# Loads on other queues, ScalarE's table load ahead of its work, and new orders of issue in a fused two-layer graph network

### What is the reference?

```python
# x: (32, 256, 128), adj: (32, 256, 256) of 0 and 1
h = maximum(layernorm(x), 0)
hW = h @ W                                     # layer 1
e = leaky_relu(hW @ (a1 + a2), 0.2)            # one logit per node
att = softmax(where(adj > 0, e[:, :, None], NEG), axis=2)
x = x + elu(att @ hW)
h = maximum(layernorm(x), 0)                   # layer 2
xc = transpose(h)                              # channels first
c = relu(bn1(conv1d(xc, conv1_w)))             # 1 tap
c = bn2(conv1d(c, conv2_w, pad=8))             # 17 taps
x_conv = transpose(relu(c + xc))
s = h @ w_se.T + b_se                          # 3 features
A = exp(-squared_distance(s, s)) * adj
msg = relu(h @ w_msg.T + b_msg)
x_nmp = A @ msg
gi = concat(x_conv, x_nmp) @ w_ih.T + b_ih
gh = h @ w_hh.T + b_hh
r, z = sigmoid(gi_r + gh_r), sigmoid(gi_z + gh_z)
n = tanh(gi_n + r * gh_n)
x = x + (1 - z) * n + z * h
```

### Which lines change?

SyncE's queue takes over five loads from ScalarE's (attention weights, the last graph's adjacency, a bias, and the hidden and input weights of the GRU cell), ScalarE's takes over the small `mid` weights, and SyncE's order is new: conv2's weights stand ahead of the second pair's adjacency. The call `table()`, a small exponential, moves from the middle of ScalarE's order to the place right behind its load issues. In conv2's parts the waits are issued only where a stage, or a group of weights, is met first. `hidden_whole` waits for `hTH_ready` in place of `hT_full`. The orders of TensorE, ScalarE, VectorE and GpSimd are new. The helper `spare` gets another form, and a helper `warm_up` is added; neither is called. No product and no element-wise operation is added or left out.

```diff
@@ -338,11 +338,15 @@
 
             load_x(0)
             load_adj(0)
+            sp.dma_start(att_sb[:, :], att).then_inc(att_loaded, 16)
+            load_conv2(0)
             load_x(2)
+            load_conv2(1)
             load_adj(2)
-            sp.dma_start(mid_raw[:, :], mid).then_inc(mid_loaded, 16)
-            load_conv2(0)
-            load_conv2(1)
+            load_adj(3)
+            sp.dma_start(b_ms[:, :], ms_bias.partition_broadcast(128)).then_inc(ms_bias_loaded, 16)
+            sp.dma_start(hh_raw[:, :, :], hh).then_inc(hh_loaded, 16)
+            sp.dma_start(ih_raw[:, :, :], ih).then_inc(ih_loaded, 16)
             for q in range(GRAPHS):
                 t, c = tokens(q)
@@ -417,11 +421,11 @@
                 pool.tensor_scalar(has[:, t, 1, b], counts[:, t, 0, b], float(N), -1.0, ALU.is_lt,
                                    ALU.mult).then_inc(kinds_ready, 1)
 
+            pads()
             constants()
             rstd(0, var0, var0_ready, rstd0, rstd0_ready)
+            rstd(1, var0, var0_ready, rstd0, rstd0_ready)
             attention_vector()
-            rstd(1, var0, var0_ready, rstd0, rstd0_ready)
-            pads()
             row_kinds(0)
             row_kinds(1)
             rstd(2, var0, var0_ready, rstd0, rstd0_ready)
@@ -442,10 +446,14 @@
                 pe.matmul(result, wL, mH, start=False, stop=False, skip_group_check=shared)
                 return pe.matmul(result, wH, mL, start=False, stop=stop, skip_group_check=shared)
 
-            def spare(free, n):
+            def spare(n):
 
                 for _ in range(n):
-                    pe.matmul(free[:, 0:128], ident[:, :], ident[:, :], start=True, stop=True)
+                    pe.matmul(P_hT[0][:, 0:128], ident[:, :], ident[:, :], start=True, stop=True)
+
+            def warm_up(n):
+                pe.wait_ge(ident_ready, 1)
+                spare(n)
 
             def attention_weights():
                 pe.wait_ge(a_bc_ready, 1)
@@ -549,6 +557,8 @@
             PARTS = [(TAPS + a if a < SUMS else TAPS - 1, 0, a) for a in [SUMS] + list(range(SUMS))]
             COMMON = len(PARTS)
             PARTS += [(k, 1 + k % 2, k // 2) for k in range(TAPS)]
+            GROUPS = [group_of(k) for k, _, _ in PARTS]
+            FIRSTS = [n for n in range(len(PARTS)) if GROUPS[n] not in GROUPS[:n]]
 
             def part(t, n):
                 k, source, a = PARTS[n]
@@ -560,17 +570,19 @@
 
             def common_high(t, n0, n1):
 
-                pe.wait_ge(oddH_ready, t + 1)
+                if n0 == 0:
+                    pe.wait_ge(oddH_ready, t + 1)
                 for n in range(n0, n1):
                     k, result, mH, mL = part(t, n)
-                    if t == 0:
+                    if t == 0 and n in FIRSTS:
                         pe.wait_ge(w2_low, group_of(k) + 1)
                     pe.matmul(result, w2H[:, k, :], mH, start=(n == 0), stop=False)
                     pe.matmul(result, w2L[:, k, :], mH, start=False, stop=False)
 
             def common_low(t, n0, n1):
 
-                pe.wait_ge(oddL_ready, t + 1)
+                if n0 == 0:
+                    pe.wait_ge(oddL_ready, t + 1)
                 for n in range(n0, n1):
                     k, result, mH, mL = part(t, n)
                     last = pe.matmul(result, w2H[:, k, :], mL, start=False, stop=(n + 1 == COMMON))
@@ -579,12 +591,12 @@
 
             def conv2_parts(t, n0, n1):
 
-                pe.wait_ge(diffL_ready, t + 1)
                 if n0 == COMMON:
+                    pe.wait_ge(diffL_ready, t + 1)
                     pe.wait_ge(*[(hT_ready, 1), (xcp_ready, 2)][t])
                 for n in range(n0, n1):
                     k, result, mH, mL = part(t, n)
-                    if t == 0:
+                    if t == 0 and n in FIRSTS:
                         pe.wait_ge(w2_low, group_of(k) + 1)
                     last = passes(result, w2H[:, k, :], w2L[:, k, :], mH, mL, n == COMMON, n + 1 == len(PARTS), k % 2 == 1)
                 if n1 == len(PARTS):
@@ -653,23 +665,23 @@
 
             degrees(0)
             attention_weights()
+            neighbours(0)
             degrees(1)
-            neighbours(0)
+            project(0)
+            neighbours(1)
+            project(1)
             degrees(2)
-            neighbours(1)
-            project(0)
             degrees(3)
-            project(1)
             neighbours(2)
+            project(2)
             hidden_state(0)
-            project(2)
             hidden_state(1)
+            residual(0)
             conv1(0)
+            conv1(1)
             messages(0)
-            conv1(1)
+            hidden(0, 0)
             messages(1)
-            residual(0)
-            hidden(0, 0)
             common_high(0, 0, 1)
             common_high(0, 1, 2)
             common_high(0, 2, 3)
@@ -679,115 +691,115 @@
             common_high(0, 6, 7)
...
-            conv2_parts(1, 24, 25)
             residual(1)
-            conv2_parts(1, 25, 26)
+            hidden(1, 1)
+            hidden(1, 0)
+            nmp_gate(1, 1)
+            conv_gate_high(2, 1)
+            conv_gate_low(2, 1)
             hidden(1, 2)
-            hidden(1, 0)
+            conv_gate_high(3, 1)
+            conv_gate_low(3, 1)
             nmp_gate(1, 0)
-            nmp_gate(1, 2)
-            conv_gate_high(2, 2)
             conv_gate_high(2, 0)
             conv_gate_low(2, 0)
             conv_gate_high(3, 0)
+            conv_gate_low(3, 0)
+            nmp_gate(1, 2)
+            conv_gate_high(2, 2)
             conv_gate_low(2, 2)
-            conv_gate_low(3, 0)
             conv_gate_high(3, 2)
             conv_gate_low(3, 2)
-            hidden(1, 1)
-            nmp_gate(1, 1)
-            conv_gate_high(2, 1)
-            conv_gate_low(2, 1)
-            conv_gate_high(3, 1)
-            conv_gate_low(3, 1)
 
         @block.scalar
         def _(act):
@@ -799,11 +811,7 @@
                 t, b = blocks(1)
                 act.dma_start(x_sb[:, t, b], x[1]).then_inc(x_loaded[1], 16)
                 act.dma_start(adjT_sb[:, 0, 1], adjT[1]).then_inc(adj_loaded[1], 16)
-                act.dma_start(att_sb[:, :], att).then_inc(att_loaded, 16)
-                act.dma_start(adjT_sb[:, 1, 1], adjT[3]).then_inc(adj_loaded[3], 16)
-                act.dma_start(b_ms[:, :], ms_bias.partition_broadcast(128)).then_inc(ms_bias_loaded, 16)
-                act.dma_start(hh_raw[:, :, :], hh).then_inc(hh_loaded, 16)
-                act.dma_start(ih_raw[:, :, :], ih).then_inc(ih_loaded, 16)
+                act.dma_start(mid_raw[:, :], mid).then_inc(mid_loaded, 16)
 
             def table():
 
@@ -887,7 +895,7 @@
 
             def hidden_whole(u):
                 t, c = columns(u)
-                act.wait_ge(hT_full, u + 1)
+                act.wait_ge(hTH_ready, u + 1)
                 act.activation(hT[:, t, c], P_hT[u][:, c], ACT.Relu).then_inc(hT_ready, 1)
 
             def residual(t):
@@ -966,84 +974,84 @@
 
 
             loads()
+            table()
+            front(0)
+            w1_weights()
+            row_counts(0)
+            front(1)
             attention_weights()
-            row_counts(0)
-            front(0)
-            front(1)
+            sums_out(0)
             row_counts(1)
-            sums_out(0)
             weights(0)
+            far_part(0)
             weights(1)
             sums_out(1)
-            far_part(0)
-            row_counts(2)
-            normalise(2, x_sb, rstd0, shift0, shift0_ready, n0, n0_ready[2])
             far_part(1)
             elu(0)
+            normalise(2, x_sb, rstd0, shift0, shift0_ready, n0, n0_ready[2])
+            elu(1)
+            front(2)
             conv2_high(0)
-            w1_weights()
+            row_counts(2)
             hh_weights()
             row_counts(3)
-            elu(1)
-            table()
-            front(2)
+            weights(2)
+            sums_out(2)
+            sums_out(3)
             conv2_high(1)
-            sums_out(2)
-            weights(2)
-            sums_out(3)
+            far_part(2)
+            hidden_high(0)
+            hidden_high(1)
             hidden_whole(0)
-            hidden_high(0)
-            far_part(2)
             hidden_whole(1)
-            hidden_high(1)
             conv2_high(2)
+            conv2_high(3)
...
-            residual(1)
             new_hidden(1)
+            update_gate(2)
+            update_gate(3)
             reset_gate(2)
             reset_gate(3)
             new_state(2)
-            update_gate(2)
-            update_gate(3)
             new_state(3)
 
         @block.vector
@@ -1356,136 +1364,136 @@
                 dve.scalar_tensor_tensor(x2T[:, t, c], gated_change[:, t, c], -0.5, base[:, c], ALU.mult, ALU.add).then_inc(x2T_ready, 1)
 
 
+            statistics(0, x_sb, st0)
+            moments(0, st0, mv0)
+            variance(0, mv0, var0, var0_ready)
+            statistics(1, x_sb, st0)
```

(271 more changed lines are left out.)

22 lines of the change are left out of this document (2 added, 20 removed).

### What does the profiler show before the change?

How to read it: one execution, slowest core, us unless ns; L and a number is a source line. 1 busy time by engine, 2 the same in 40 slices (tenths; PEclk the granted TensorE clock), 3 DMA queues, 4 the chain that set the end, 5 groups by cost and what they waited for, 6 DMA issues and landing times.

```text
span 78.6 us, 1680 instructions; the slowest of 8 cores (77.0 to 78.6 us)
## 1 busy us (share of the span) xinstructions
PE 57.4 (73%) x363; PEld 52.6 (67%) x363; DVE 55.5 (71%) x200; ACT 42.2 (54%) x103; POOL 14.9 (19%) x45
## 2 busy tenths in 40 slices
PE   0003173799119998999999899999999999999000
PEld 0003062799018996799999797898899999887000
DVE  1064285977999849998978698994038954788960
ACT  0000047259983754796995983849367425393500
POOL 3030175462055970000047000000000000000000
PEclk9999999999975559999999999999999999999996
DMA  0898989700000000000000000000000000000303
GB/s 0 179 263 243 297 220 339 284 20 0 4 0 0 0 4 4 0 8 0 0 0 0 8 0 0 0 0 0 0 8 4 0 0 0 4 0 8 133 11 123
DMA packets 2602, 4.26 MB, mean 54 GB/s; under 512 B 288, under 2 KB 1568, under 8 KB 2592
## 3 DMA queue, kind: packets, MB, share of 16 engines
q1 hardware_dynamic: 1584, 2.69, 11.4%
q10 hardware_dynamic: 1008, 1.45, 6.3%
HBM read 3.62 MB, written 0.52 MB: 53 GB/s over the span
## 4 chain that ended last, share of the span: by engine, by line
PE 63%; DMA 9%; DVE 9%; issue 8%; ACT 4%; SPq 1%; ACTq 1%; DVEq 1%
DMA x_sb<-tokens 9%; PE bank L441 9%; PE bank L442 8%; PE bank L443 8%; PE bank L473 5%; PE bank L568 3%; PE bank L569 3%; PE bank L576 3%; PE bank L492 2%; PE bank L649 2%; PE bank L485 2%; PE bank L529 2%; ACT n L822 2%; PE bank L634 2%; PE bank L641 2%
## 5 line engine op out<-in xcount | busy, mean ns | idle before, releaser
L441 PE MATMUL bank<-diffH,w2H 128*128 128x256 f32 x34 | 9.9, 293 | 0.0
L401 POOL TENSOR_TENSOR rstd<-var,minus_half 128x2 f32<-128x2 f32 (+1 forms) x6 | 6.4, 1069 | 17.1 <-DVE var L1084 17.1
L442 PE MATMUL bank<-diffH,w2L 128*128 128x256 f32 x34 | 9.6, 283 | 0.0
L443 PE MATMUL bank<-diffL,w2H 128*128 128x256 f32 x34 | 9.6, 282 | 0.0
L460 PE MATMUL bank<-maskT 128*128 128x2 f32 x16 | 3.9, 345 | 7.2 <-DVE maskT L1062 7.2
L460 PEld LDWEIGHTS bank<-maskT 128*128 128x128 f32 x16 | 3.8, 327 | 7.1 <-issue 7.1
L795 ACT ACT_TABLE_LOAD x1 | 1.3, 1283 | 10.9 <-PE bank L452 10.9
L441 PEld LDWEIGHTS bank<-diffH,w2H 128*128 128x128 f32 x34 | 6.4, 188 | 0.4 <-issue 0.2
L473 PE MATMUL bank<-maskT,h0H 128*128 128x258 f32 x8 | 3.0, 470 | 5.1 <-ACT h0H L829 5.1
L442 PEld LDWEIGHTS bank<-diffH,w2L 128*128 128x128 f32 x34 | 6.4, 189 | 0.0
L443 PEld LDWEIGHTS bank<-diffL,w2H 128*128 128x128 f32 x34 | 6.4, 189 | 0.0
(11 more groups left out here) (163 smaller groups left out, 194.2 us busy)
## 6 DMA issues: line engine op xcount, KB each, us to landing
w_raw<-conv SPq DMA_DIRECT2D x1, 576.0 KB, 12.7
adjT_sb<-adjT ACTq DMA_DIRECT2D x2, 256.0 KB, 6.7
adjT_sb<-adjT SPq DMA_DIRECT2D x2, 256.0 KB, 6.5
w_raw<-conv SPq DMA_DIRECT2D x1, 512.0 KB, 11.0
out<-c SPq DMA_DIRECT2D x4, 128.0 KB, 1.9
ih_raw<-ih ACTq DMA_DIRECT2D x1, 384.0 KB, 12.8
x_sb<-tokens SPq DMA_DIRECT2D x1, 256.0 KB, 7.2
hh_raw<-hh ACTq DMA_DIRECT2D x1, 192.0 KB, 11.9
```

The costliest lines, as they stand in the source:

```text
L401: pool.tensor_tensor(result[:, t, b], var[:, t, b], minus_half[:, b], ALU.pow).then_inc(ready, 1)
L441: pe.matmul(result, wH, mH, start=start, stop=False, skip_group_check=shared)
L442: pe.matmul(result, wL, mH, start=False, stop=False, skip_group_check=shared)
L443: return pe.matmul(result, wH, mL, start=False, stop=stop, skip_group_check=shared)
```

### How fast was the old version?

| | |
|---|---|
| time, median of 3 | 80.28 us (80.04 to 80.89) |
| the profiled execution's own time | 80.15 us |
| span of its slowest core | 78.6 us (cores 77.0 to 78.6) |
| TensorE busy | 57.4 us (73%) |
| TensorE weight loads busy | 52.6 us (67%) |
| VectorE busy | 55.5 us (71%) |
| ScalarE busy | 42.2 us (54%) |
| GpSimd busy | 14.9 us (19%) |
| HBM read, written | 3.62 MB, 0.52 MB |

### Faster or slower?

Run time went down by 2.8%.

| | before | after |
|---|---|---|
| time, median | 80.27 us (80.04 to 80.89) | 78.14 us (77.74 to 78.44) |
| ratio, with its 95% interval | | 0.972 (0.965 to 0.979) |
| the same two kernels in a second set of runs | 80.47 us | 78.61 us, ratio 0.977 (0.971 to 0.982) |
| spans of the 8 cores | 77.0 to 78.6 us | 75.5 to 76.6 us |

What follows compares the result with a forecast made beforehand. TensorE, full from about 33 us, was taken to bound the kernel, ahead of that a VectorE and ScalarE chain it waits for; 80.3 - 2.7 - 0.3 + 0.5 = 77.8 us, between 75.2 and 80.4.

Steps and rivals of the forecast that it cites:

- main term: Ahead of conv2: of the 3.5 us by which the first neighbour product comes earlier, 2.7 us is gained when conv2 begins.
- The early chain: VectorE and ScalarE ahead of the first neighbour product: statistics' wait and table load leave, product at 9.5 us, 3.5 us earlier.
- The step that failed: Between first neighbour product and conv2: despite full VectorE at 20 to 24 us, 2.7 us is kept and passes to the end.
- the two early waits: Ahead of the first neighbour product: VectorE's wait for the third token load, and ScalarE's 1.28 us table load; removal gives 3.5 us.
- Fewer waits and the last gate: From conv2 to the end: fewer waits there and the new last gate are worth 0.3 us.
- The clock: TensorE ahead of conv2: a thinner stretch of work may take half clock into conv2, costing 0.5 us.
- The way to the other side: One long load queue: late adjacency and hidden weights stall ScalarE, conv2 begins at half clock, 82 us; slower given 0.15.

### Why the time came near the forecast while its main term failed

The forecast was 77.8 us, with a gain of 2.7 us ahead of conv2, 0.3 us for fewer waits and the new last gate, and 0.5 us lost to TensorE's clock. Measured were 78.14 us, but the gain lies elsewhere, and the near total is luck: 2.6 us too much ahead of conv2 stands against 1.2 us too little behind it and 0.5 us for the clock that were not lost.

- **The main cause of the gain** is the order of work in the conv2 stretch and the choice of the last gate (the gate of the GRU cell whose products TensorE does last). From conv2's first product to TensorE's last the kernel took 39.52 us before and 38.70 us after (mean of the 8 cores), from there to VectorE's last operation 3.45 and 2.80 us. These 0.82 and 0.65 us are 1.47 of the 1.66 us by which the mean span fell. With only the last gate put back the second stretch was 3.45 us again, and the kernel took 79.40 us in place of 78.14 (78.61 in a second set). That the order of work gave most of the 0.82 us is inferred: the removed waits gave 0.13 to 0.15 us of it, net, and the last gate 0.10 us, and the old order was not put back by itself.
- **The early chain**: that the statistics' wait and the table load would leave the chain, and the first neighbour product come some 3.5 us earlier, was right in kind and 2.86 us in size (12.75 to 9.89 us, mean; the forecast was 9.5 us, from 13.07 us on the slowest core). On the slowest core 0.51 us of it went to a wait for the `mid` weights ahead of the degree counts; on the other seven that product does not wait.
- **The step that failed** is that 2.7 us of this would be kept when conv2 begins. Kept were 0.10 us (32.41 to 32.31 us); in a second profile of the same kernel conv2 began 0.20 us later than before (32.61 us). VectorE, full between 20 and 24 us in both kernels, now does the second pair's scores, low parts and shares first, so that the first pair's layer-2 normalisation starts 0.96 us later than before. What came last, though, was TensorE: on all 8 cores the first pair's transposes start right behind the second pair's projection, 1.2 us after unit 0 is normalised, and from the second pair's masks (20.41 us on the slowest core) to conv2 TensorE stands still for only 0.8 to 1.3 us, at half clock most of the way. With the two early waits taken off the kernel before and nothing else, the first neighbour product came 1.89 us earlier and conv2 0.32 us, as VectorE then stood 1.82 us for the attention vector (1.28 before) and 0.63 us for conv2's weights (mean). With the first pair put ahead again, its transposes came 2.2 us earlier, and conv2 1.16 us later: TensorE had to do the second pair's projection, the messages and the hidden products without a break from 28.98 to 34.20 us (slowest core), almost all at half clock. So behind the early waits stand the next waits of VectorE and TensorE's work at half clock, and taking off one shows the next. How much each would give with the others gone was not tried.
- **Fewer waits and the last gate**, sized at 0.3 us, were the mis-sized term: with the order of the products 1.47 us. The waits are a small part of it. With them put back the conv2 stretch grew by 0.13 and 0.15 us in two runs, with gaps among the first products (0.19 us from start to start in place of 0.12), partly given back at a later wait for ScalarE that they absorb. The largest single place of the new order is the second pair's transposes, which start 0.58 us behind the start of the product ahead of them before and 0.30 us after (mean of the 8 cores). The forecast took "the products are unchanged" to mean that their stretch is unchanged. In the profile TensorE's idle time in that stretch fell only from 0.29 to 0.01 us (mean); the rest of the 0.82 us lies in the starts of products that overlap, and doesn't show as idle.
- **The clock**: the forecast added 0.5 us for half clock that reaches into conv2. Full clock did come later, at 28.96 us against 28.02 (mean), but on every core ahead of conv2's first product, so no such cost reached conv2's products.
- **The way to the other side**, ScalarE standing at the hidden weights on the one long queue, did not come about: in after ScalarE's longest wait for a load behind its first work was 0.96 us, and that was for a load of its own short queue.

Left open: the timed gain is 2.1 us in one set of runs and 1.9 in the other, that of the mean span 1.66 us (1.31 with the second profile of after). The time is that of the slowest core, and the cores of before lie further apart (77.0 to 78.6 us) than those of after (75.5 to 76.6 us); what draws them together was not isolated.

### What carries over to other kernels?

Before a gain at the front is carried through to the end, ask what the next engine does with the time: list what else must be done ahead of the stage that bounds the kernel, on every engine, and credit no more than the smallest slack. The busy time of pipelined products hides gaps, so compare the starts of neighbouring products. And choose as the last of several independent products the one that leaves the engine behind it the least work and lets it start at once; here that was worth 0.65 us for no added work.

### What did the runs show of the hardware?

TensorE runs at half clock well into this kernel, also where the granted clock is shown as 1.00. TensorE's timeline of after, four transposes of 128x128 each, early and late:

```profile
28.52 1.05 PE L500 MATMUL bank<-ident,x 128*128 128x128 f32 x4
...
64.53 0.60 PE L500 MATMUL bank<-ident,x 128*128 128x128 f32 x4
```

The first four take 1.05 us, the last four 0.60 us. The projection's products tell the same of both kernels: in after four of them take 1.06 us at 25.53 us, where its windows show a granted clock of 1.00, and in before four take 1.06 us at 26.40 us, where they show 0.50 (first line of each kernel):

```profile
25.53 1.06 PE L493 MATMUL bank<-att_sb,zT 128*128 128x128 f32 x4
```

```profile
26.40 1.06 PE L485 MATMUL bank<-att_sb,zT 128*128 128x128 f32 x4
```

So both kernels ran there at 1.2 GHz, and the 1.00 of after is what the view shows ahead of the first recorded change (29.43 us on that core). Before had been at 2.4 GHz once by then, on three of its eight cores. On the slowest, the granted clock rose at 19.36 us and fell at 22.77 us, after TensorE had gone idle; four such products in that stretch:

```profile
19.25 0.66 PE L485 MATMUL bank<-att_sb,zT 128*128 128x128 f32 x4
```

On that core the 0.50 on which the forecast's clock term rested did follow an idle stretch, of 3.42 us; after had not been at full clock before that point on any core. The Trainium skill (TensorE: Matmul & The Clock Gate, What's actually happening) has half rate as the default state, which activity releases; the trace agrees, as four such products took 1.06 us in before at 17.12 us, ahead of the first rise.

A wait put ahead of a product did not cost the same everywhere: with every wait of conv2's parts put back the opening products were 0.19 to 0.20 us apart, and soon behind them 0.12 us, with as many waits among them.
